# Nine 512-column bf16 matmuls per step, into a PSUM bank that nobody reads, in the first token pass of a convolution, attention and mixture kernel

## The chip, the cores and the metric

The kernel runs on all 8 cores of one Trainium2 chip. Each core works on one of eight images of 56 x 56 positions with 64 channels, and no core waits for another. The metric is the device time in microseconds of the slowest core; the time before is the median of three runs.

## What is computed

The reference has two layers. The first is a convolution block: a deformable 3x3 convolution (16 groups, each tap sampled bilinearly at an offset computed from the data), an added residual, a layer norm, and a feed-forward net with 256 hidden values and an added residual. The second is an attention that takes, for each token by itself, the 64 x 64 products of its query and key channels, then a mixture of 8 experts of which each token uses two. Cut to what matters here:

```python
y = x + dcnv3(layer_norm(x, ln1_g, ln1_b), ...)          # ends with: out @ out_w.T + out_b
h = layer_norm(y, ln2_g, ln2_b)
h = gelu(h @ fc1_w.T + fc1_b)
x = y + (h @ fc2_w.T + fc2_b)
t = to_tokens(x)
t = t + attention(_ln_t(t), Wq, bq, Wk, bk, Wv, bv)
t = t + experts(_ln_t(t), gate_w, gate_b, W1, b1, W2, b2)
```

## The kernel before, in words

One program runs per core, in four stages that follow each other: the convolution (some 1135 us), the first token pass (some 80 us), the attention, and the experts. The order of the work is written out by hand for each engine, and semaphores tie the engines together. The change touches only the first token pass, in `token_stage`.

The pass works on 7 blocks of tokens (`TILE_COLUMNS`, L72: six of 4 x 128 tokens and one of 128; `NTB` is 7). For a block b, the work goes round four engines. The names in brackets are the tiles by which the trace shows it; the trace shows each float32 matmul as two instructions, so that its counts are twice those of the program, and it calls both `tm1` and `tm2` simply `tm`.

- PE transposes the sampled values (`samp_transposes`, L1168, `tr_s`); ACT copies them out (`samp_copy`, L1400, `samp_t`); PE multiplies by the output weights (`out_projection`, L1173, `tm<-w_out`).
- DVE adds the residual (`first_sum`, L1560) and does the first part of the layer norm "h" (`norm_first`, L1524); POOL takes the power -0.5 (`rstd`, L1740, `stat`); DVE multiplies (`norm_second`, L1542, `xn`).
- PE transposes that (`h_transposes`, L1182, `tr_h`); ACT copies it out (`h_copy`); PE does the first layer (`fc1`, L1192, `fc_a`), ACT the gelu (`gelus`), PE the second layer (`fc2`, L1203, `tm<-w_fc,g`).
- DVE adds that (`second_sum`, L1567), then comes a second norm "n" in the same three parts, and PE transposes it for the attention (`n_transposes`, L1187, `tr_n`), which ACT copies out.

The blocks are in flight together. PE's loop over steps t (L1350) does, in each step, the parts of different blocks in this order, each only where its block exists:

```python
for t in range(NTB + 5):
    if 0 <= t - 2 < NTB: h_transposes(t - 2)
    if t < NTB: samp_transposes(t)
    if 0 <= t - 1 < NTB: out_projection(t - 1)
    if 0 <= t - 5 < NTB: n_transposes(t - 5)
    if 0 <= t - 2 < NTB: fc1(t - 2)
    if 0 <= t - 3 < NTB: fc2(t - 3)
    if t == NTB + 3: project(0)
```

`h_transposes(b)` waits for DVE's `xn` of block b, `out_projection(b)` for ACT's copy and for `first_sum(b - 1)`, `fc2(b)` for the two gelus of its block and for `second_sum(b - 1)`. DVE's iteration (L1694) does `first_sum` and `norm_first` "h", `second_sum` and `norm_first` "n" of a block three earlier, then both `norm_second`. Once, after the norm "n" of block 3, POOL also sets a row of ones in `nt` (L1779) before it goes on to the next `rstd`.

Behind the last steps come `project(0)` (L1212, `kq_ps` and `mix_ps`), the copies of ACT, `prepare` on DVE, the products `qd` on POOL (`diagonal`, L1758) and only then the first `scores` on PE (`s_ps`). Before the pass PE and the others wait for `MEMSETS` = 6 small fills by DVE (L1349, L1683 to L1688). In this pass, seven of the eight PSUM banks are in use.

In the text below, a step is named by its t, and T2 is the start of `h_transposes` in step 2, T3 that in step 3, and so on; T0 is the start of the pass on PE.

Of the kernel before, what the change touches and what calls it, by code (L numbers as in the profile page):

```python
# [15 lines left out]
F32 = mybir.dt.float32  # L16
F16 = mybir.dt.float16
BF16 = mybir.dt.bfloat16
# [50 lines left out]
TP, NT = 128, 4  # L69
# [3 lines left out]
NTB = len(TILE_COLUMNS)  # L73
# [16 lines left out]
def norm_number(kind, b):  # L90
    return NORMS.index((kind, b))
# [54 lines left out]
def wait(eng, sem, value):  # L146

    if isinstance(value, int) and value <= 0:
        return
    eng.wait_ge(sem, value)  # L150
# [31 lines left out]
def columns(b):  # L182

    return TILE_COLUMNS[b]


def first_column(b):
    return sum(TILE_COLUMNS[:b])
# [780 lines left out]
def token_stage(nc, d, samp_dram, out, sem, tokens_in):  # L969
    with ExitStack() as ctx:  # L970
        def sb(name, shape, dt=F32):
            return ctx.enter_context(nc.sbuf_tensor(name, shape, dt))
# [16 lines left out]
        two_ident = sb("two_ident", [TP, C])  # L989
        ones = sb("ones", [1, TP])  # L990
        half_power = sb("half_power", [TP, NT])

        u = sb("u", [TP, NCOL, C])
        nt = sb("nt", [C + 1, NCOL * TP // 16, 2, 16])
# [46 lines left out]
        pa = ExitStack()  # L1041
        tr_a = [pa.enter_context(nc.psum_tensor(n, [128, 512], F32)) for n in ("tr_s", "tr_h", "tr_n")]
        fc_a = pa.enter_context(nc.psum_tensor("fc_a", [128, 2, 512], F32))
        tm2 = pa.enter_context(nc.psum_tensor("tm2", [128, 2, NT, C], F32))
        tm1 = pa.enter_context(nc.psum_tensor("tm1", [128, 2, NT, C], F32))
        pa.close()
        pb = ExitStack()
        s_ps = pb.enter_context(nc.psum_tensor("s_ps", [128, 4, 512], F32))
# [12 lines left out]
        s_init = sem("token_zeroed")  # L1061
# [59 lines left out]
                (w_2, "w_2"), (w_2b, "w_2b"), (one_of, "c_one_of"), (two_ident, "c_two_ident"))  # L1121
        CONSTS, LATE_CONSTS = 16 * len(tokens_in.weights), 16 * len(LATE)

        MEMSETS = 6
        LNS = 4
        PRS = 6
        GATES = 8
# [24 lines left out]
        def _(pe):  # L1152
            def mm(dst, lhs, rhs, start=True, stop=True, **kw):
                return nc.tensor.matmul(dst, lhs, rhs, start=start, stop=stop, **kw)  # L1154

            def transposes(dst, src, n):
                i = mm(dst[0:C, 0:TP], src[:, 0, :], ident[:])
                for l in range(1, n):
                    i = nc.tensor.transpose(dst[0:C, l * TP:(l + 1) * TP], src[:, l, :], ident[:])
                return i  # L1160

            def pair_transposes(dst, src, b):
                m = halves(b)
                for j in range(pairs(b)):
                    i = mm(dst[0:m * C, j * TP:(j + 1) * TP], src[:, 2 * j:2 * j + m].rearrange("p l c -> p (l c)"), ident[:])
                return i

            def samp_transposes(b):  # L1168
                pe.wait_ge(s_s[b], 16)
                wait(pe, s_tsf, b)  # L1170
                pair_transposes(tr_s, s_in[:, first_column(b):first_column(b) + columns(b)], b).then_inc(s_ts, 1)

            def out_projection(b):  # L1173
                pe.wait_ge(s_tsf, b + 1)
                wait(pe, s_u1, b)
                m = halves(b) * C
                for j in range(pairs(b)):
                    i = mm(tm1[:, 0, 2 * j:2 * j + halves(b)].rearrange("p l c -> p (l c)"), samp_t[0:m, j * TP:(j + 1) * TP],
                           w_out[0:m, 0:m])
                i.then_inc(s_op, 1)  # L1180

            def h_transposes(b):  # L1182
                pe.wait_ge(s_xn, norm_number("h", b) + 1)
                wait(pe, s_thf, b)
                pair_transposes(tr_h, xn[:, 0], b).then_inc(s_th, 1)

            def n_transposes(b):  # L1187
                pe.wait_ge(s_xn, norm_number("n", b) + 1)
                wait(pe, s_nt, b)
                transposes(tr_n, xn[:, 1], columns(b)).then_inc(s_tn, 1)  # L1190

            def fc1(b):  # L1192
                pe.wait_ge(s_thf, b + 1)
                wait(pe, s_g1, 2 * b)
                n = pairs(b) * TP
                for part in range(2):
                    for h in range(halves(b)):
                        half = slice(h * C, (h + 1) * C)
                        i = mm(fc_a[:, h, part * 2 * TP:part * 2 * TP + n], w_fc1[half, part * (HID // 2):(part + 1) * (HID // 2)],
                               h_t[half, 0:n])  # L1200
                i.then_inc(s_f1, 1)

            def fc2(b):  # L1203
                pe.wait_ge(s_g1, 2 * b + 2)
                wait(pe, s_u2, b)
                for l in range(columns(b)):
                    at = slice(l // 2 * TP, (l // 2 + 1) * TP)
                    mm(tm2[:, 0, l, :], g1[:, b % 2, 0, l % 2, at], w_fc2[:, 0, :], True, False)
                    i = mm(tm2[:, 0, l, :], g1[:, b % 2, 1, l % 2, at], w_fc2[:, 1, :], False, True)
                i.then_inc(s_f2, 1)  # L1210

            def project(q):  # L1212

                if q == 0:
                    pe.wait_ge(s_late, LATE_CONSTS)
                    pe.wait_ge(s_ones, 1)
                    pe.wait_ge(s_u1, NTB)
                    pe.wait_ge(s_nt, 1)
                wait(pe, s_kqc, q)
                for k in range(units(q)):  # L1220
                    first = (q * GU + k) * 4
                    i = mm(kq_ps[:, k, :], nt[:, first:first + 4].rearrange("c r a t -> c (r a t)"), w_qkv[:, 0:2 * C])
                i.then_inc(s_kq, 1)
                wait(pe, s_at, 3 * (q - 2))
                wait(pe, s_vs, q)
                n, first = units(q) * 4, q * GU * 4
                mm(mix_ps[:, 0:n * 16], w_v[:].rearrange("c h j -> c (h j)"), nt[:, first:first + n, 0, :]).then_inc(s_vt, 1)
# [17 lines left out]
            def sums(n):  # L1245
# [4 lines left out]
                if n == 0:  # L1250
                    pe.wait_ge(s_init, MEMSETS + 2)
                pe.wait_ge(s_ex, 2 * n + 2)
# [52 lines left out]
            def gate_broadcast(k):  # L1305
# [6 lines left out]
                if k == 0:  # L1312
                    pe.wait_ge(s_init, MEMSETS + 4)
                wait(pe, s_hg, k - 1)
# [32 lines left out]

            pe.wait_ge(s_const, CONSTS)
            pe.wait_ge(s_init, MEMSETS)  # L1349
            for t in range(NTB + 5):  # L1350
                if 0 <= t - 2 < NTB:
                    h_transposes(t - 2)
                if t < NTB:
                    samp_transposes(t)
                if 0 <= t - 1 < NTB:
                    out_projection(t - 1)
                if 0 <= t - 5 < NTB:
                    n_transposes(t - 5)
                if 0 <= t - 2 < NTB:
                    fc1(t - 2)  # L1360
                if 0 <= t - 3 < NTB:
                    fc2(t - 3)
                if t == NTB + 3:
                    project(0)
            for n in range(NU):
# [30 lines left out]
        def _(act):  # L1396
# [88 lines left out]
            act.wait_ge(s_const, CONSTS)  # L1485
            act.wait_ge(s_init, MEMSETS)
            for t in range(NTB + 5):
# [30 lines left out]
        def _(dve):  # L1518
            V = nc.vector
# [162 lines left out]

            V.memset(ones[:], 1.0).then_inc(s_init, 1)  # L1683
            V.memset(half_power[:], -0.5).then_inc(s_init, 1)
            V.memset(vst[:], 0.0).then_inc(s_init, 1)
            V.memset(g_b[:], 0.0).then_inc(s_init, 1)
            V.memset(x_in[UT:TP, NCOL - 1], 0.0).then_inc(s_init, 1)
            V.memset(s_in[UT:TP, NCOL - 1], 0.0).then_inc(s_init, 1)  # L1688
            dve.wait_ge(s_init, MEMSETS)
            for h in range(2):  # L1690
# [48 lines left out]
        def _(pool):  # L1739
# [26 lines left out]

            pool.wait_ge(s_init, MEMSETS)
            pool.wait_ge(s_const, CONSTS)
# [18 lines left out]
def build(nc, d, out):  # L1787
    samp_dram = nc.dram_tensor("samp_dram", (TOKENS, C), F32, kind="Internal").ap()
    with ExitStack() as ctx:
        def sem(name):  # L1790
            return ctx.enter_context(nc.semaphore(name))

        tokens_in = TokenInputs(nc, ctx, sem)
        conv_stage(nc, d, samp_dram, sem, tokens_in)
        token_stage(nc, d, samp_dram, out, sem, tokens_in)
# [58 lines left out]
```

## Time and profile before

| what | us |
|---|---|
| median of 3 runs (lowest, highest) | 1535.89 (1532.42, 1535.9) |
| the profiled execution's own time | 1534.78 |
| its span on the slowest core, core 6 | 1532.6 |
| spans of the eight cores | 1524.1 to 1532.6 |
| PE busy on core 6 | 1406.3 (92%) |
| DVE busy | 1295.3 (85%) |
| ACT busy | 1069.8 (70%) |
| POOL busy | 768.2 (50%) |

The profile is of one execution, on its slowest core. PE is TensorE's matmul, PEld its weight loads, which can lie beside matmuls. PEclk is the share of full clock that TensorE was granted: 1.00 is 2.4 GHz and 0.50 is 1.2 GHz, and a stretch in between held both. A bracket behind a row of the timeline gives the idle time of that engine just before it and which instruction ended the idleness. What the pass costs is the time from its first matmul to the first `s_ps`.

### The profile page before, as it was taken

What the parts mean: (1) busy time and instruction counts of PE and PEld (TensorE: products, weight loads), DVE (VectorE), ACT (ScalarE), POOL (GpSimd) and SP (SyncE); (2) the same over time, 40 slices, a digit from 0 to 9 for tenths busy, and PEclk for the clock granted to TensorE, in tenths of its full rate; (3) what the DMA queues carried; (4) which work ended last, traced back from release to release, by engine and by line L of the source; (5) the groups of instructions that cost most, each with busy time, mean ns of one, the idle gap of its engine ahead of it and who ended that gap; (6) DMA issues with size and microseconds to landing.
All of it is one profiled execution on the core that took longest, in us unless ns stands there. A gap on an engine that the chain in (4) does not pass through costs nothing. (4 is left out here: it accounts for less than half of the span.)

```text
span 1532.6 us, 28866 instructions; the slowest of 8 cores (1524.1 to 1532.6 us)
## 1 busy us (share of the span) xinstructions
PE 1406.3 (92%) x10244; PEld 1144.0 (75%) x10244; DVE 1295.3 (85%) x4268; ACT 1069.8 (70%) x1647; POOL 768.2 (50%) x871
## 2 busy tenths in 40 slices
PE   4898999999999999999999999999967799996998
PEld 2698888899988998999899998999966533322333
DVE  6699998999899998999899999999976478885653
ACT  2587778787877887788877787788823377762543
POOL 3778886887778644544455445544423333320000
PEclk9999999999999999999999999999988599995998
DMA  1100000000000000000000000000010000000000
GB/s 51 43 1 1 12 5 1 1 10 4 5 1 2 13 8 2 1 10 11 1 1 9 5 8 1 10 10 2 1 38 1 0 1 1 1 1 0 5 7 11
DMA packets 23659, 11.44 MB, mean 7 GB/s; under 512 B 19185, under 2 KB 23115, under 8 KB 23511
## 3 DMA queue, kind: packets, MB, share of 16 engines
q1 hardware_dynamic: 23516, 9.61, 2.4%
q8 instruction: 81, 1.33, 0.4%
q14 instruction: 62, 0.51, 0.1%
HBM read 4.99 MB, written 1.61 MB: 4 GB/s over the span
## 5 line engine op out<-in xcount | busy, mean ns | idle before, releaser
L503 PEld LDWEIGHTS t_ps<-tab,hx 112*124 112x124 f32 (+1 forms) x7200 | 930.9, 190 | 85.0 <-DVE acc L844 59.5
L503 PE MATMUL t_ps<-tab,hx 112*124 112x116 f32 (+1 forms) x7200 | 953.5, 273 | 37.4 <-DVE acc L844 35.6
L614 ACT ACTIVATE ab<-ring,hat_bias 112x496 f32<-112x496 f32 (+1 forms) x1008 | 628.6, 633 | 214.5 <-PE ring L492 211.3
L844 DVE CUSTOM_DVE_ANT_0 t_ps<-t_ps,hy 124x261 f32<-124x261 f32 (+1 forms) x1600 | 634.9, 456 | 63.0 <-PE t_ps L503 62.8
L492 PE MATMUL ring<-stk,sel 108*112 108x496 f16 (+1 forms) x1008 | 361.4, 359 | 6.1 <-ACT ab L614 3.3
L885 POOL TENSOR_TENSOR dy<-iota_y,py 128x522 f32<-128x522 f32 x224 | 224.2, 1001 | 237.9 <-DVE hx L798 237.9
L798 DVE TENSOR_SCALAR hx<-ab 112x1488 f32<-112x1488 f32 (+1 forms) x336 | 329.5, 981 | 9.6 <-POOL hy L906 7.0
L906 POOL TENSOR_TENSOR hy<-dy,mask 128x522 f32<-128x522 f32 x224 | 212.8, 971 | 169.5 <-DVE hx L798 162.1
L844 DVE DVE_READ_ACCUMULATOR2_ANT acc<- 124x1 f32 (+1 forms) x1600 | 219.8, 137 | 0.0
L492 PEld LDWEIGHTS ring<-stk,sel 108*112 108x112 f16 x1008 | 133.9, 133 | 12.5 <-ACT ab L614 9.6
L1398 ACT ACTIVATE e<-s_ps 128x1024 f32<-128x1024 f32 x98 | 95.0, 1021 | 42.4 <-PE s_ps L1154 42.4
L603 ACT ACTIVATE dy<-dy 128x1044 f32<-128x1044 f32 (+1 forms) x112 | 109.4, 977 | 2.1
L599 ACT ACTIVATE dy<-dy 128x1044 f32<-128x1044 f32 (+1 forms) x112 | 108.9, 972 | 0.0
L1763 POOL TENSOR_TENSOR qd<-zq,slot 128x512 f32<-128x512 f32 x49 | 49.6, 1042 | 113.0 <-DVE zq L1588 113.0
L934 POOL TENSOR_TENSOR x<-x,tap_product 64x224 f32<-64x224 f32 x96 | 93.4, 973 | 7.5
L1743 POOL TENSOR_TENSOR stat<-stat,half_power 128x4 f32<-128x4 f32 (+1 forms) x21 | 20.2, 963 | 143.0 <-DVE stat L1540 143.0
L1154 PE MATMUL s_ps<-qd,kst 32*128 32x512 f32 x392 | 75.9, 659 | 14.4 <-POOL qd L1763 13.0
L1672 DVE TENSOR_TENSOR he<-he,gb_ps 128x512 f32<-128x512 f32 (+1 forms) x56 | 35.2, 629 | 50.8 <-PE gb_ps L1154 49.4
L1398 ACT ACTIVATE he<-fc_c,w_1b 128x512 f32<-128x512 f32 (+1 forms) x56 | 34.1, 638 | 56.3 <-PE fc_c L1154 56.2
L895 POOL TENSOR_TENSOR samp<-acc,zeros 128x16 f32<-128x16 f32 x113 | 67.4, 597 | 6.9 <-DVE acc L844 5.8
L931 POOL TENSOR_TENSOR tap_product<-xpad,dw_taps 64x224 f32<-64x224 f32 x96 | 67.2, 700 | 4.3
L1154 PEld LDWEIGHTS s_ps<-qd,kst 32*128 32x128 f32 x392 | 23.2, 188 | 60.1 <-issue 35.8
(168 smaller groups left out, 1055.9 us busy)
## 6 DMA issues: line engine op xcount, KB each, us to landing
stk<-xfr SPq DMA_DIRECT2D x84, 34.9 KB
sel<-in_c_sel_dram SPq DMA_DIRECT2D x1, 850.5 KB
x_in<-in_x_dram SPq DMA_DIRECT2D x6, 128.0 KB, 2.6
s_in<-samp_dram SPq DMA_DIRECT2D x6, 128.0 KB, 2.9
out_dram<-o_sb SPq DMA_DIRECT2D x6, 128.0 KB, 2.0
w<-in_w_dram SPq DMA_DIRECT2D x1, 512.0 KB
samp_dram<-samp SPq DMA_DIRECT2D x4, 124.0 KB
x_in<-in_x_dram SPq DMA_DIRECT2D x2, 224.0 KB, 5.4
```

The lines of the kernel that those rows point to most:

```text
L492: nc.tensor.matmul(bank(t, "px", g, p)[0:KH, 0:n], sel[:, j % CH, :], stk[:, j // CH, 0:n], start=True, stop=True).then_inc(s_fill, 1)
L503: i = nc.tensor.matmul(t_ps[0:m, n % 2, p, 0:YC], hx[:, g % 2, first:first + m], tab[:, g * YC:(g + 1) * YC], start=True, stop=True)
L599: nc.scalar.activation(dy_of(u), dy_of(u), ACT.Abs).then_inc(s_da, 1)
L603: nc.scalar.activation(dy_of(u), dy_of(u), ACT.Relu, scale=-1.0, bias=1.0).then_inc(s_dr, 1)
L614: nc.scalar.activation(ab[:, v % 2, p, 0:n], bank(t, "px", g, p)[0:KH, 0:n], ACT.Abs, bias=hat_bias[:, 0:1]).then_inc(s_free, 1)
L798: V.tensor_scalar(hx[:, (g + 1) % 2].rearrange("q (p n) -> q p n", n=TB)[:, points, 0:n], ab[:, (ahead(t, g) - 1) % 2, points, 0:n], 1.0, ...
L844: i = V.tensor_tensor_reduce(out=tv, in0=tv, in1=hy[0:m, g % 2, l], scale=1.0, scalar=0.0, op0=ALU.mult, op1=ALU.add, accum_out=acc[0:m, g ...
L885: i = Q.tensor_tensor(dy_of(u)[:, at], iota_y[0:LT, :].unsqueeze(1).unsqueeze(1).to_broadcast([LT, n, P, RY]), of_block(py, u)[:, at], ALU ...
L906: i = Q.tensor_tensor(hy[:, u % 2, at], dy_of(u)[:, at], of_block(mask, u)[:, at], ALU.mult)
L934: Q.tensor_tensor(dst, dst, over_tokens(vec[:, 2:3]) if k == 0 else product, ALU.add).then_inc(s_tap, 1)
L1154: return nc.tensor.matmul(dst, lhs, rhs, start=start, stop=stop, **kw)
L1398: return nc.scalar.activation(dst, src, f, **kw)
```

## The change

PE gets a function `keep_busy` of three matmuls, each with 128 columns of a bf16 tile `filler` (all ones) as its weights and the whole 128 x 512 tile as what streams. They write the eighth PSUM bank, named `spare`, which nobody reads. The function is called three times in each of the steps 0 to 9: ahead of `out_projection`, ahead of `fc1`, and at the end of the step, so nine matmuls per step and 90 in all. DVE fills the tile at the start of the stage, a seventh fill that all engines wait for.

```diff
+        filler = sb("filler", [TP, 512], BF16)
...
         tm1 = pa.enter_context(nc.psum_tensor("tm1", [128, 2, NT, C], F32))
+        spare = pa.enter_context(nc.psum_tensor("spare", [128, 512], F32))
         pa.close()
...
-        MEMSETS = 6
+        MEMSETS = 7
+        FILLERS = 3
...
+            def keep_busy():
+                for _ in range(FILLERS):
+                    mm(spare[:], filler[:, 0:TP], filler[:])
+
             for t in range(NTB + 5):
                 if 0 <= t - 2 < NTB:
                     h_transposes(t - 2)
                 if t < NTB:
                     samp_transposes(t)
+                if t < NTB + 3:
+                    keep_busy()
                 if 0 <= t - 1 < NTB:
                     out_projection(t - 1)
                 if 0 <= t - 5 < NTB:
                     n_transposes(t - 5)
+                if t < NTB + 3:
+                    keep_busy()
                 if 0 <= t - 2 < NTB:
                     fc1(t - 2)
                 if 0 <= t - 3 < NTB:
                     fc2(t - 3)
+                if t < NTB + 3:
+                    keep_busy()
                 if t == NTB + 3:
                     project(0)
...
             V.memset(half_power[:], -0.5).then_inc(s_init, 1)
+            V.memset(filler[:], 1.0).then_inc(s_init, 1)
```

PE's order at the start of the pass, steps 0 and 1 and the first instruction of step 2, before (each row is line, operation, output and inputs, size and count in the program):

```order
L1154 MATMUL tr_s<-ident,s_in 128x128 x4
L1154 MATMUL tm<-w_out,samp_t 128x128 x2
L1154 MATMUL tr_h<-ident,xn 128x128 x2
L1154 MATMUL tr_s<-ident,s_in 128x128 x2
L1154 MATMUL tm<-w_out,samp_t 128x128 x2
```

The same place now:

```order
L1157 MATMUL tr_s<-ident,s_in 128x128 x2
L1157 MATMUL spare<-filler 128x512 x9
L1157 MATMUL tr_s<-ident,s_in 128x128 x2
L1157 MATMUL spare<-filler 128x512 x3
L1157 MATMUL tm<-w_out,samp_t 128x128 x2
L1157 MATMUL spare<-filler 128x512 x6
L1157 MATMUL tr_h<-ident,xn 128x128 x2
L1157 MATMUL tr_s<-ident,s_in 128x128 x2
```

Twelve of the new matmuls now stand ahead of the first `tm`, and six behind it, ahead of `tr_h`.

PE's order in step 6, a step in which every part but one tile of `tr_s` is present, before:

```order
L1154 MATMUL tr_h<-ident,xn 128x128 x2
L1154 MATMUL tr_s<-ident,s_in 64x128
L1154 MATMUL tm<-w_out,samp_t 128x128 x2
L1154 MATMUL tr_n<-ident,xn 64x128
L1159 MATMUL tr_n<-ident,xn 64x128 x3
L1154 MATMUL fc_a<-h_t,w_fc 128x256 x4
L1154 MATMUL tm<-w_fc,g 128x64 x8
```

The same step now:

```order
L1157 MATMUL tr_h<-ident,xn 128x128 x2
L1157 MATMUL tr_s<-ident,s_in 64x128
L1157 MATMUL spare<-filler 128x512 x3
L1157 MATMUL tm<-w_out,samp_t 128x128 x2
L1157 MATMUL tr_n<-ident,xn 64x128
L1162 MATMUL tr_n<-ident,xn 64x128 x3
L1157 MATMUL spare<-filler 128x512 x3
L1157 MATMUL fc_a<-h_t,w_fc 128x256 x4
L1157 MATMUL tm<-w_fc,g 128x64 x8
L1157 MATMUL spare<-filler 128x512 x3
```

Three stand between `tr_s` and `tm<-w_out`, three behind the `tr_n` and three at the end of the step; nothing else on PE has moved.

## Rows read from the trace of the kernel before

**Rows 1.** Stretches of core 6: length, busy time by engine, granted clock, DMA share, GB/s

```profile
1179.00:1186.40 7.40, 5.56 (x39) 4.23 (x39) 5.64 (x14) 3.12 (x5) 2.92 (x4) 0.96 0.00 0
1186.40:1195.20 8.80, 8.78 (x36) 6.75 (x36) 4.45 (x15) 2.84 (x4) 4.62 (x5) 0.50 0.00 0
...
1219.00:1225.00 6.00, 5.98 (x26) 3.26 (x26) 0.31 (x1) 3.77 (x7) 0.00 (x0) 0.50 0.00 0
```

**Rows 2.** PE's timeline on core 6: start, length, line, tiles, count, idle before

```profile
1139.63 1.19 PE L1154 MATMUL tr_s<-ident,s_in 128*128 128x128 f32 x4 [7.33 <-DVE s_in L1688]
1141.47 1.19 PE L1154 MATMUL tr_s<-ident,s_in 128*128 128x128 f32 x4 [0.65 <-ACT samp_t L1398]
...
1148.14 1.22 PE L1154 MATMUL tr_h<-ident,xn 128*128 128x128 f32 x4 [4.62 <-DVE xn L1558]
...
1163.22 0.71 PE L1154 MATMUL tr_h<-ident,xn 128*128 128x128 f32 x4 [1.62 <-DVE xn L1558]
...
1170.47 1.22 PE L1154 MATMUL tr_h<-ident,xn 128*128 128x128 f32 x4
1171.49 1.06 PE L1154 MATMUL tr_s<-ident,s_in 128*128 128x128 f32 x4
1172.34 1.06 PE L1154 MATMUL tm<-w_out,samp_t 128*128 128x128 f32 x4
1173.33 0.69 PE L1154 MATMUL tr_n<-ident,xn 128*64 128x128 f32 x2
...
1179.06 0.71 PE L1154 MATMUL tr_h<-ident,xn 128*128 128x128 f32 x4 [0.72 <-DVE xn L1558]
...
1186.42 1.23 PE L1154 MATMUL tr_h<-ident,xn 128*128 128x128 f32 x4 [0.71 <-DVE xn L1558]
...
1195.20 0.69 PE L1154 MATMUL tr_h<-ident,xn 128*64 128x128 f32 x2
...
1201.78 0.69 PE L1154 MATMUL tr_n<-ident,xn 128*64 128x128 f32 x2
...
1205.94 0.69 PE L1154 MATMUL tr_n<-ident,xn 128*64 128x128 f32 x2 [1.94 <-DVE xn L1558]
...
1209.89 0.69 PE L1154 MATMUL tr_n<-ident,xn 128*64 128x128 f32 x2
1219.02 2.09 PE L1154 MATMUL s_ps<-qd,kst 32*128 32x512 f32 x8 [8.44 <-POOL qd L1763]
```

**Rows 3.** Half microseconds of core 6 in which the granted clock turned, same columns

```profile
1151.50:1152.00 0.50, 0.50 (x6) 0.39 (x5) 0.45 (x2) 0.48 (x2) 0.00 (x0) 0.81 0.00 0
1155.00:1155.50 0.50, 0.00 (x0) 0.00 (x0) 0.50 (x1) 0.00 (x0) 0.50 (x2) 0.60 0.00 0
```

**Rows 4.** PE's timeline on core 5, whose clock was full at these places

```profile
1162.27 0.71 PE L1154 MATMUL tr_h<-ident,xn 128*128 128x128 f32 x4 [0.40 <-DVE xn L1558]
...
1163.80 1.13 PE L1154 MATMUL fc_a<-h_t,w_fc 64*128 64x256 f32 x8
...
1185.97 0.71 PE L1154 MATMUL tr_h<-ident,xn 128*128 128x128 f32 x4 [0.71 <-DVE xn L1558]
```

**Rows 5.** An f16 matmul of 496 columns in the convolution, what follows it, its weight load

```profile
600.27 0.37 PE L492 MATMUL ring<-stk,sel 108*112 108x496 f16 x1
600.48 0.80 PE L503 MATMUL t_ps<-tab,hx 112*124 112x116 f32 x6
...
600.17 0.13 PEld L492 LDWEIGHTS ring<-stk,sel 108*112 108x112 f16 x1
```

**Rows 6.** DVE's timeline on core 6: the largest fill at the start

```profile
1138.29 0.91 DVE L1685 MEMSET vst<- 128x1024 f32 x1 [0.16 <-issue]
```

**Rows 7.** DVE on core 6: `second_sum` of block 5, and what it waited for

```profile
1201.88 0.42 DVE L1571 TENSOR_TENSOR u<-ub,tm 128x256 f32<-128x256 f32 x1 [1.55 <-PE tm L1154]
```

**Rows 8.** Core 5: DVE's `second_sum` of blocks 3 and 5, and POOL's fill

```profile
1188.51 0.42 DVE L1571 TENSOR_TENSOR u<-ub,tm 128x256 f32<-128x256 f32 x1
...
1199.11 0.41 DVE L1571 TENSOR_TENSOR u<-ub,tm 128x256 f32<-128x256 f32 x1
...
1192.12 5.42 POOL L1779 MEMSET nt<- 1x6400 f32 x1
```

## The prediction

> **What bounds the kernel now.** I first read the table of the spans, since the slowest core is the metric, and then asked for the timeline of PE on that core in the pass that is changed. From T0 at 1139.63 to the first `s_ps` at 1219.02 it takes 79.4 us [rows 2], 5% of the span. So whatever nine matmuls per step do, they do it within these 79 us; a change of 0.3% of the kernel's time (4.6 us, about what a measurement of this kernel can tell from no change) would be 6% of the pass.
>
> Then the stretches of the pass. In the 7.4 us of step 6 PE is busy for 5.56 us at a granted clock of 0.96; the 8.8 us of step 7 it is busy throughout, at 0.50, so at 1.2 GHz [rows 1]. The same three groups of matmuls (`tr_h`, `tr_s`, `tm`) take 1173.33 - 1170.47 = 2.86 us there [rows 2] and 1163.80 - 1162.27 = 1.53 us on core 5 at full clock [rows 4], a factor of 0.535. So two kinds of bound alternate. At full clock a step is bound by a round trip: `tr_h`, `tr_s`, `tm<-w_out`, the sums and norm of DVE, then the next `tr_h`, with the idle bracket `<-DVE xn` of 0.7 us in the rows of 1179.06 and 1186.42 [rows 2]. At 1.2 GHz PE itself is the bound, as in step 7.
>
> The clock turned several times. It rose to full in the half microsecond from 1151.5, some 3.4 us after PE had begun to work without a gap at 1148.14 [rows 2, 3]. It fell in that from 1155.0, with PE at 0.00 busy [rows 3]. It was low all through step 7 although PE had no gap there [rows 1].
>
> **What the change does, part by part.** It moves nothing; it adds 90 matmuls on PE and one fill on DVE.
>
> The price of one new matmul. An f16 matmul of 496 columns in the convolution starts at 600.27 and the next one at 600.48, so 0.21 us at full clock; its weight load of 0.13 us started at 600.17, ahead of it, and the 0.21 us hold none for it [rows 5]. For 512 columns that gives 0.217 us, so 0.65 us for three and 1.95 us for nine; at half the clock 0.43, 1.3 and 3.9 us. The lower end is this; the upper end is 0.21 + 0.13 = 0.34 us at full clock, with the load standing bare. I take the lower one, since it is the nearest in kind and carries no wait between its neighbours, and neither do the three of a group.
>
> The Trainium skill, "TensorE: Matmul & The Clock Gate", section "The mechanism" of its Part 3, says that a weight load overlaps a matmul in flight only when it goes to other rows of the array. By that rule the new ones, all on 128 rows, would pay their load each; the rows of the convolution speak against it, with 108 and 112 rows. It is the second rival below.
>
> The fill: 1024 float32 columns take DVE 0.91 us [rows 6]; 512 of bf16 are a quarter of the bytes and half of the elements, so 0.23 to 0.46 us, and every engine waits for it: **+0.3 us**.
>
> Up to T2. Now nine of the new matmuls stand ahead of the second `tr_s` and three more ahead of the first `tm`. All 12 lie on the path: the sum and norm of block 0 wait for that `tm`. They cover the 0.65 us of idleness ahead of 1141.47 [rows 2] and 0.2 us of a pipeline's end. At 1.2 GHz: 12 x 0.43 - 0.85 = 4.3 us. If the clock rises 3.4 us after T0, as it did after 1148.14, the first 5.6 cost 2.4 us and the others 1.4 us, and `tr_s` and `tm` gain 0.85: 3.8 - 0.85 - 0.85 = 2.1 us. I take the middle, **+3.2 us**. The six behind the `tm` fall into the 4.62 us in which PE waits for `xn` [rows 2].
>
> T2 to T4, 15.08 us before (1148.14 to 1163.22 [rows 2], two steps of 7.54 at 1.2 GHz on the path). In step 2, three of the nine lie on the round trip, those ahead of `tm`. PE idles for 2.0 to 3.3 us ahead of T2, and I take the clock as fallen there, as it fell in 1155.0 to 1155.5 [rows 3]: 7.54 + 1.3 = 8.84. From there on PE has dense work and I take full clock: step 3 is 7.54 - 1.33 + 0.65 = 6.86. Together 15.7: **+0.6 us**.
>
> T4 to T7, 23.20 us before (7.25, 8.59 and 7.36 [rows 2]). At full clock each is 7.25 or 7.36 plus the 0.65 on the round trip, so 7.9, 7.9 and 8.0. PE's own work is 5.56 [rows 1] + 1.95 = 7.5 us and fits, with the other six matmuls in its idle time. Together 23.8: **+0.6 us**. So in a step that already had full clock the change costs 0.65, and what it saves is in a step that had not.
>
> T7 to `second_sum` of block 5: 15.46 us before (1186.42 [rows 2] to 1201.88 [rows 7], where DVE waited 1.55 us for PE). At full clock another wait is late next: POOL's 5.42 us fill of `nt`, behind which the norm "n" of block 4 stands. On core 5, at full clock, `second_sum` of block 3 comes 1188.51 - 1185.97 = 2.54 us after T7 and that of block 5 another 10.60 us later [rows 4, 8]. With 0.65 for the three ahead of `tm`: 13.8 us. PE's steps 7 and 8 took 8.78 and 6.58 us at 1.2 GHz (1186.42, 1195.20, 1201.78 [rows 2]), so 8.2 us at full clock, and with 15 of the new ones ahead of the last `tm` 11.5: they fit. **-1.7 us**.
>
> From there to the `tr_n` of block 5 it was 4.06 us of DVE and POOL [rows 2, 7], which hold the nine in step 9 (1.95 us) beside one `tr_n` and the short `fc2` of block 6: 0. The last piece, `tr_n` to the end of the last `tr_n`, ran from 1205.94 to 1209.89 + 0.69 at 1.2 GHz, 4.64 us [rows 2]; at full clock it is 2.5: **-2.1 us**. After it PE idles for 8.44 us as before, and the attention starts at 0.50 as before [rows 1, 2].
>
> **The sum**: 0.3 + 3.2 + 0.6 + 0.6 - 1.7 - 2.1 = +0.9 us. Against the profiled execution's 1534.78 this is 1535.7; the median of the runs is 1.1 above it, so I forecast 1536.8. The ends: with 2.1 up to T2 and step 2 at full clock as well (2.0 less), -2.2 us; with 4.3 up to T2 and the last piece at 1.2 GHz, +4.1 us.
>
> **The rivals.**
> First, slower: the clock isn't held, and the added matmuls make PE the bound of a full step. This decides from the first full step that PE does at 1.2 GHz: step 7 has 8.78 us of work there [rows 1, 2], with `tr_s` (0.85, 1172.34 - 1171.49 [rows 2]) and a full `tm` (0.4 more) it is 10.0, and with 3.9 for the nine it is 13.9 us in place of 7.9: +6.0 us for each such step. One of them gives 1542.8. All through: 4.6 up to T2; 8.8 + 12.6 in place of 15.1 up to T4 (step 3 lacks the 1.3 us of `tr_n`), +6.3; 12.6 + 13.9 + 13.5 in place of 23.2 up to T7, +16.8; 8.78 and 6.58 with 15 more, +6.4; and in step 9 nine and the next `tr_n` where 4.06 us were enough, about +3. That is 37 us, 1573. For it: step 7 was busy all along at 0.50, so busy alone is not enough. Against it: the clock rose at 1151.5 behind gapless work, and the nine close PE's gaps. I give 0.12 to one or two such steps and 0.03 to all: this is also the case in which the change does not do what keeping PE busy could do.
>
> Second, slower: the weight loads stand bare, 0.13 us for each. Up to T2 this is 12 x 0.13 = 1.6, in steps 2 and 3 0.4 each, in the next three PE becomes the bound with 5.56 + 1.95 + 1.17 = 8.7 us, 0.7 each, and 0.4 in step 7: 4.9 us, with the 0.9 above 1541.7. Against it are rows 5. 0.06.
>
> Third, faster: the clock is full from early in step 0 and is still full when the attention starts, whose first 6 us are now at 0.50 [rows 1]; from -2.2 us another 2.8 are saved (0.465 of 6.0), 1530.9. Against it: 8.44 us of idleness lie ahead of `s_ps` and no new matmul does. 0.05.
>
> **How the numbers follow.** The forecast has 0.74 and lies within 0.3% of no change. Faster by over 0.3%: 0.05. Slower by over 0.3%: 0.12 + 0.03 + 0.06 = 0.21. The range goes from 1533.0, near the forecast's low end, to 1544.0, one step at 1.2 GHz and a little more; it leaves out the third rival, two or more such steps and little else.
>
> **What would show it.** In the new profile: 90 (or a few less) `spare` matmuls spaced 0.22 us at full clock; T2 some 11.7 us after T0 in place of 8.5; a granted clock near 1.00 from step 3 to the last `tr_n`; steps 4 to 6 of 7.9 to 8.0 us with a small wait for `xn` left; `second_sum` of block 5 at 13.8 us from T7, behind POOL's fill; and from T0 to `s_ps` some 80 us. It is wrong if steps 4 to 8 hold stretches at 0.50, if the spacing is 0.34, or if PE no longer waits for DVE in a full step.

## The result and the profile after

The changed kernel takes 1536.86 us (median of 20 runs, from 1535.46) beside 1534.80 us for the kernel before (median of 20 runs, from 1531.6). The ratio is 1.0015 with a 95% interval of 1.0008 to 1.0022: about 2 us slower, and less than the 0.3% that I had named. In a few executions of any kernel the cores of one half of the chip are slower at a lower granted clock; the ratios and the averages over cores leave these out, the medians don't (128 columns would have 1536.8 us without them, in place of 1538.2). The profiled execution has a span of 1534.5 us on its slowest core, core 7, and the others lie between 1531.5 and 1534.2.

First PE's timeline on core 7 of the changed kernel, cut to the starts of steps and the new matmuls (start, length, line, tiles, count, idle before):

```profile
1141.63 1.19 PE L1157 MATMUL tr_s<-ident,s_in 128*128 128x128 f32 x4 [7.87 <-DVE s_in L1702]
1142.61 4.05 PE L1157 MATMUL spare<-filler 128*128 128x512 bf16 x9
1146.45 0.66 PE L1157 MATMUL tr_s<-ident,s_in 128*128 128x128 f32 x4
...
1152.83 0.74 PE L1157 MATMUL tr_h<-ident,xn 128*128 128x128 f32 x4 [3.33 <-DVE xn L1571]
...
1168.03 0.71 PE L1157 MATMUL tr_h<-ident,xn 128*128 128x128 f32 x4 [0.32 <-DVE xn L1571]
...
1169.02 0.81 PE L1157 MATMUL spare<-filler 128*128 128x512 bf16 x3
1169.67 0.61 PE L1157 MATMUL tm<-w_out,samp_t 128*128 128x128 f32 x4
...
1181.14 1.97 PE L1157 MATMUL tm<-w_fc,g 128*128 128x64 f32 x16 [0.44 <-DVE u L1584]
1182.94 0.81 PE L1157 MATMUL spare<-filler 128*128 128x512 bf16 x3
1183.82 0.71 PE L1157 MATMUL tr_h<-ident,xn 128*128 128x128 f32 x4
...
1186.74 0.81 PE L1157 MATMUL spare<-filler 128*128 128x512 bf16 x3
1187.48 1.13 PE L1157 MATMUL fc_a<-h_t,w_fc 64*128 64x256 f32 x8
...
1191.74 0.71 PE L1157 MATMUL tr_h<-ident,xn 128*128 128x128 f32 x4
...
1209.50 0.43 PE L1157 MATMUL tr_n<-ident,xn 128*64 128x128 f32 x2 [1.34 <-DVE xn L1571]
...
1211.80 0.69 PE L1157 MATMUL tr_n<-ident,xn 128*64 128x128 f32 x2
1220.93 2.09 PE L1157 MATMUL s_ps<-qd,kst 32*128 32x512 f32 x8 [8.44 <-POOL qd L1777]
```

Read against [rows 2]: three new matmuls take 1169.67 - 1169.02 = 0.65 us. T2 comes 11.20 us after T0, where it was 8.51. The pass, from 1141.63 to 1220.93, takes 79.3 us, where it was 79.4. Steps 5 to 7 start at `tr_h` without an idle bracket, as the rows of T6 and T7 (1183.82 and 1191.74) show; what that means is worked out further down.

Then stretches of the same core (length, busy time and count of PE, PEld, DVE, ACT, POOL, granted clock, DMA share, GB/s), cut where the clock turned:

```profile
1156.80:1211.40 54.60, 48.05 (x315) 32.28 (x313) 36.28 (x90) 20.52 (x32) 24.93 (x24) 1.00 0.00 1
1211.40:1228.50 17.10, 8.66 (x34) 3.76 (x36) 4.83 (x13) 7.99 (x16) 4.06 (x5) 0.50 0.00 1
1228.50:1385.50 157.00, 144.30 (x968) 47.95 (x960) 124.18 (x204) 113.39 (x151) 46.54 (x46) 1.00 0.00 1
1385.50:1416.20 30.70, 21.46 (x61) 9.75 (x61) 18.60 (x58) 9.94 (x15) 2.01 (x2) 0.50 0.00 0
```

On this core the clock is at 2.4 GHz for the 54.6 us from step 2 until just before the last `tr_n`; before, it was at 1.2 GHz for the whole of step 7 [rows 1]. The granted clock over the whole pass, from T0 to the first `s_ps`, rose from 0.60 to 0.70 on the eight cores (mean 0.64) to 0.86 to 0.91 (mean 0.90). One core of the eight was not held throughout: on core 1 the clock fell twice in the steps, for 3.4 us each. This is the second time, around T5:

```profile
1173.60:1177.00 3.40, 3.40 (x13) 2.27 (x12) 1.01 (x4) 0.56 (x1) 1.32 (x2) 0.50 0.00 0
```

The fourth row of core 7 is the opening of the experts, 30.7 us at 1.2 GHz. Before, that opening looked otherwise on five of the eight cores; this is core 0 of the kernel before:

```profile
1384.10:1404.60 20.50, 9.02 (x37) 6.09 (x37) 13.55 (x39) 4.51 (x8) 2.80 (x3) 0.50 0.00 0
1404.60:1408.00 3.40, 3.40 (x14) 1.23 (x14) 2.67 (x8) 1.27 (x2) 0.00 (x0) 1.00 0.00 0
1408.00:1411.40 3.40, 3.40 (x11) 1.32 (x11) 1.99 (x5) 1.53 (x2) 0.00 (x0) 0.50 0.00 0
1411.40:1483.00 71.60, 69.75 (x293) 27.70 (x293) 44.85 (x124) 38.12 (x59) 3.57 (x4) 1.00 0.03 7
```

There the clock was up for 3.4 us at 1404.6 and again, for 71.6 us, from 1411.4, while on core 7 after the change it is low until 1416.2. So I took five marks on every core of every profiled execution: the first `tr_s`, the first and the last `s_ps`, the first `gb_ps`, and the end. The means over the eight cores, in us, with two columns from the timed runs beside them: the average of all cores' spans, and the median of the time, which goes by the slowest core and is some 2 us above its span:

| kernel | first `tr_s` at | the pass | first to last `s_ps` | to first `gb_ps` | experts | average core | median time |
|---|---|---|---|---|---|---|---|
| before | 1140.5 | 79.5 | 157.3 | 23.8 | 128.5 | 1528.2 | 1534.8 |
| the change | 1140.9 | 79.0 | 158.3 | 23.7 | 131.3 | 1533.0 | 1536.9 |
| fill only | 1140.7 | 78.4 | 157.3 | 23.8 | 126.6 | 1528.9 | 1536.8 |
| no lead | 1141.4 | 77.4 | 158.0 | 23.8 | 131.0 | 1530.9 | 1536.4 |
| six off the path | 1140.7 | 72.9 | 158.8 | 24.0 | 125.5 | 1522.0 | 1528.0 |
| 128 columns | 1141.0 | 78.8 | 157.3 | 23.8 | 127.7 | 1529.6 | 1538.2 |
| zeros | 1140.6 | 78.9 | 158.2 | 23.7 | 131.0 | 1532.4 | 1536.4 |
| delay 0.91 | 1140.5 | 79.1 | 158.2 | 23.7 | 130.2 | 1531.9 | 1536.5 |
| delay 1.8 | 1140.7 | 81.7 | 159.1 | 23.8 | 128.1 | 1532.5 | 1539.0 |
| delay 3.5 | 1140.4 | 83.1 | 157.6 | 23.7 | 130.5 | 1535.0 | 1540.9 |
| six, 50 at the experts | 1140.8 | 72.9 | 158.7 | 22.8 | 131.5 | 1526.4 | 1534.9 |
| six, 34 at the attention | 1141.2 | 73.3 | 154.9 | 23.7 | 130.9 | 1523.4 | 1529.0 |
| six, both gaps | 1140.8 | 73.5 | 155.1 | 22.1 | 126.4 | 1517.4 | 1523.7 |
| six, both gaps, more | 1140.8 | 72.8 | 154.9 | 22.1 | 125.9 | 1518.0 | 1523.6 |

The stage columns are of one execution each, the medians of 5 to 20, the average core of 5 to 18 (before: of 62, made beside the experiments). Neither of the two stages behind the pass was touched in the first ten rows. Still, `s_ps` takes near 156.7 or near 159.2 us on nearly every core, and the experts 124.5, 126.5, 127.4, 130.2 or 133.2. In the change the time from the first `s_ps` to the end is 312.9 to 313.6 us on all eight cores; before it was near 307.6 on five, 310.5 on one and 313.6 on two.

The lengths follow the granted clock. These are the experts of the kernel before on cores 1, 0 and 7, the same instructions each time:

```profile
1405.31:1529.80 124.49, 118.72 (x494) 48.76 (x493) 67.95 (x190) 60.59 (x99) 3.57 (x4) 0.95 0.03 7
1402.13:1529.60 127.47, 121.70 (x494) 49.94 (x493) 68.04 (x190) 60.80 (x99) 3.57 (x4) 0.93 0.03 7
1397.89:1531.10 133.21, 127.41 (x494) 51.16 (x493) 68.06 (x190) 60.75 (x99) 3.57 (x4) 0.88 0.03 7
```

From 0.95 to 0.88 of full clock the stage gets 8.7 us longer, all of it in PE's busy time (118.72 to 127.41).

### The profile page after: what moved, and what is told of

The parts are those of the page before. It is cut to its first block and busy times, and to the rows that moved or that the text cites. A ratio compares the mean times of both kernels' runs of the same rounds, so it can differ in the third digit from the quotient of the medians.

```text
span 1534.5 us, 29047 instructions; the slowest of 8 cores (1531.5 to 1534.5 us)
## 1 busy us (share of the span) xinstructions
PE 1413.0 (92%) x10334; PEld 1140.4 (74%) x10334; DVE 1298.0 (85%) x4269; ACT 1071.0 (70%) x1647; POOL 768.1 (50%) x871
```

## The experiments

**Fill only.** The 90 matmuls are taken out, the tile, its fill and the seventh wait stay; the output is unaffected.

```diff
-                if t < NTB + 3:
-                    keep_busy()
...
             V.memset(filler[:], 1.0).then_inc(s_init, 1)
```

> The change with all 90 spare matmuls taken out again and only the seventh fill of DVE and the wait for it kept. Both theories expect the first matmul of the pass 0.3 to 0.5 us later and the clock in the pass as before (mean length over the cores 79.5 us). If the matmuls cause the 2 us of the change, this runs within 1 us of the kernel before. If merely shifting the later stages by half a microsecond is enough to change how they meet the clock, the attention (156.7 or 159.2 us) or the experts (124.5 to 133.2 us) change their length on many cores and the time moves by 1 us or more.

1536.79 us, ratio 1.0011 (1.0002 to 1.0020): 1.8 us over the kernel before, by the medians, with nothing left of the matmuls. (From here on, medians are set against executions of the kernel before made beside each experiment, with medians of 1534.96, 1534.62 and 1534.72.) A delay of half a microsecond thus comes out as 0.3 to 3 us. The stage lengths of its one profile do not show this cost: only core 6, with 133.3 us for the experts, is long. The time, which is the slowest core's, is as late as in the change, but the average core isn't: it takes 1528.9 us beside 1528.2, where the change has 1533.0. So the matmuls aren't needed for a loss of 2 us in the metric, but they make most of the 4.8 us by which the average core got longer.

**Delays.** In the kernel before, a fill of k x 1024 columns stands on the chain from the pass to the attention (k = 1, 2, 4; nobody reads `pad`).

```diff
+        pad = sb("pad", [TP, 1024])
...
                 dve.wait_ge(s_kqc, q + 1)
+                if q == 0:
+                    V.memset(pad[:], 0.0)
```

> The kernel before with one more fill of 1024 float32 columns on DVE (0.91 us) between the copy of kq and the first reduction, on the chain from the pass to the attention. If later stages only follow, the time grows by 0.9 us. If their length depends on where they meet the turns of the clock, the attention and the experts take other lengths on many cores and the time grows by clearly more or less than 0.9.

> The same with 2048 columns, 1.8 us. If later stages only follow, +1.8 us over the kernel before. If their length depends on where they meet the turns of the clock, another amount than 1.8, and not twice that of the fill of 1024 columns.

> The kernel before with a fill of 4096 columns (3.6 us) on the chain to the attention; 0.91 us gave +1.5 and 1.8 us gave +4.0. If the excess over the delay grows with it, +6 us or more. If it depends on where the later stages meet the turns of the clock, it need not grow: +3 to +5 us, less than 2 us over its own length, in spite of twice the delay.

0.91 us gave +1.5 us by the medians (ratio 1.0015, 1.0006 to 1.0024: 0.9 to 3.7 us), which is still in keeping with 0.9. 1.8 us gave +4.0 (1.0030, 1.0019 to 1.0040: 2.9 to 6.1), which is more than itself. The longest, 3.47 us in its trace, gave +6.2 (1.0035, 1.0022 to 1.0049: 3.4 to 7.5). That is just over the bound that I had set for an excess that grows, and the interval reaches to both sides of it, so this third one doesn't decide between the two: the excess is 0.6, 2.2 and 2.7 us by the medians, and only in the second case does the interval exclude the delay's own length. The average core shows it more clearly: it takes 3.7, 4.3 and 7.3 us more than the one of the kernel before beside it. So a delay ahead of the attention isn't simply handed on.

**No lead.** The 12 matmuls ahead of the first `out_projection` are out, 78 stay.

```diff
-                if t < NTB + 3:
+                if 2 <= t < NTB + 3:
                     keep_busy()
                 if 0 <= t - 1 < NTB:
                     out_projection(t - 1)
...
-                if t < NTB + 3:
+                if 1 <= t < NTB + 3:
                     keep_busy()
```

> The change without the 12 spare matmuls that stand ahead of the first out_projection (nine in step 0, three in step 1); 78 are left. By the term of the prediction the path up to T2 gets 2.1 to 3.2 us shorter: T2 comes 8.5 us after T0 and the pass takes 76 to 77 us on average in place of 79.0, with steps 4 to 6 at 7.9 still. Together with the kernel that has six per step it splits the 6 us of the pass into what stands ahead of the first out_projection and what the three per step on the round trip cost (3.3 to 3.9 us). The time lies between 1528 and 1536 us.

1536.38 us, ratio 1.0008 (1.0000 to 1.0017), just outside the 1528 to 1536 that I had expected. T2 is back at 8.5 us after T0, 2.2 us earlier than the 10.7 us that the change has on average over the cores. The pass is only 1.6 us shorter, 77.4 us in place of the expected 76 to 77: on six of eight cores the clock now fell once more, on core 0 of this kernel (same columns as above):

```profile
1157.10:1174.20 17.10, 14.15 (x99) 10.06 (x98) 9.61 (x22) 5.93 (x11) 7.49 (x9) 1.00 0.01 1
1174.20:1177.60 3.40, 3.40 (x14) 2.39 (x12) 1.07 (x4) 0.56 (x1) 1.40 (x2) 0.50 0.00 0
1177.60:1211.70 34.10, 31.14 (x202) 20.66 (x200) 24.41 (x62) 12.67 (x19) 16.00 (x14) 1.00 0.00 1
```

That is 3.4 us around T5 with PE busy all the time at 1.2 GHz, the first rival in small: steps 4 and 5 of this core take 17.1 us, where core 3 of this kernel, held throughout, takes 15.8.

**Six off the path.** Only the groups ahead of `fc1` and at the end of each step stay, from step 1 on: 54 matmuls.

```diff
                     samp_transposes(t)
-                if t < NTB + 3:
-                    keep_busy()
                 if 0 <= t - 1 < NTB:
                     out_projection(t - 1)
...
-                if t < NTB + 3:
+                if 1 <= t < NTB + 3:
                     keep_busy()
```

> Only the six matmuls per step that stand ahead of fc1 and at the end of the step are kept, from step 1 on; none in step 0 and none ahead of out_projection. Leaves 54 of the 90. By the working of the prediction the 12 on the path up to T2 (2 to 3 us) and three per step on the round trip (0.65 us each in steps 3 to 7, 1.3 in step 2) go, and the clock stays full from step 3 on: the pass takes 72 to 73.5 us on every core in place of 79.0, steps 4 to 6 take 7.25 to 7.36. If the later stages were indifferent the time would be 5 to 6 us under that of the change, some 1531 us. The rival: with six the clock falls again in some steps and the pass takes 75 us or more.

1528.04 us, ratio 0.9955 (0.9942 to 0.9967): 6.9 us faster than the kernel before. The pass takes 72.9 us on average, inside the forecast of 72 to 73.5 us, though not on every core (71.5 to 73.9). On core 3, steps 4 to 6 take 7.26, 7.25 and 7.37 us, from the rows of `tr_h`. On core 0 the last steps run as this row says:

```profile
1171.60:1198.90 27.30, 24.13 (x162) 16.55 (x162) 21.28 (x51) 10.73 (x17) 14.52 (x12) 1.00 0.00 1
```

With six the clock isn't held quite as well: on six of the eight cores it fell for 3.4 us around T5, on core 0 until the start of this row, and steps 4 and 5 take 15.8 us there in place of core 3's 14.5. So the rival that I had named came in part, but the pass stayed well under its 75 us. It was the place of the matmuls that cost the gain: of the 6.1 us between 79.0 and 72.9, 2.2 stood ahead of T2, and the rest is what the groups ahead of `tm` put on the round trip, less what the falls cost here.

**128 columns.** The change with a quarter of the columns.

```diff
-                    mm(spare[:], filler[:, 0:TP], filler[:])
+                    mm(spare[:, 0:TP], filler[:, 0:TP], filler[:, 0:TP])
```

> The change with 128 columns in place of 512 in each of the 90 spare matmuls, so a quarter of their time: 0.06 us each at full clock by the row of the 496 columns, nine on a step 0.5 us. If it is gaplessness alone that holds the clock, nothing is held, as the gaps of PE stay: the clock falls in steps 4 to 8 as in the kernel before and the pass takes 79 to 81 us. If a little work per gap is enough, it takes 74 us or less, since only 0.2 us per step and 0.7 us up to T2 lie on the path, and the time is 1530 us or less.

Only part of it is held. On core 0:

```profile
1163.50:1180.60 17.10, 13.34 (x116) 11.43 (x114) 11.86 (x29) 6.71 (x11) 8.68 (x11) 1.00 0.01 2
1180.60:1187.40 6.80, 6.65 (x29) 4.63 (x29) 3.66 (x11) 1.85 (x3) 1.81 (x2) 0.50 0.00 0
```

The clock still falls in the steps, for 6.8 us here. Over the pass the granted clock is 0.75 in the mean of the cores (0.71 to 0.78), between the 0.64 of the kernel before and the 0.90 of the change, and the pass takes 78.8 us. The time is unclear: 1538.16 us by the median, ratio 1.0014 (0.9988 to 1.0040).

**Zeros.** The change with the tile filled with zeros.

```diff
-            V.memset(filler[:], 1.0).then_inc(s_init, 1)
+            V.memset(filler[:], 0.0).then_inc(s_init, 1)
```

> The change with the tile of the spare matmuls filled with zeros in place of ones. If the granted clock follows that PE is at work and not what it multiplies, the clock in the pass is full from some 1155 us to 1212 us as in the change and the time is that of the change within 1 us, 1536 to 1538 us. If it follows the data, the pass holds long stretches at 0.50, steps of up to 13.9 us, and takes 90 us or more.

1536.41 us, ratio 1.0005 (0.9984 to 1.0026), and the same clock, on core 0:

```profile
1156.50:1211.10 54.60, 47.94 (x314) 32.20 (x313) 36.46 (x90) 20.48 (x32) 24.76 (x24) 1.00 0.00 1
```

So ones and zeros hold the clock alike.

**Gaps behind the pass.** To the kernel with six, more spare matmuls are added in PE's gaps in the two later stages, written to a bank of `s_ps` while nobody needs it.

```diff
+            def fill_gap(k):
+                for _ in range(k):
+                    mm(s_ps[:, 3, :], filler[:, 0:TP], filler[:])
...
+            fill_gap(34)
             for n in range(NU):
...
             permute(NG - 2)
+            fill_gap(24)
             permute(NG - 1)
...
                     if e == W_AT and c + 1 < NTB:
+                        if c + 1 == 0:
+                            fill_gap(26)
                         gate_transposes(c + 1)
```

The first has only the 24 and 26, at the opening of the experts; the second has all three; the third only the 34 ahead of the first scores; the fourth has all three, with 27 and 33.

> The kernel with the six off the path, and 50 more spare matmuls in the two gaps of PE at the opening of the experts (24 ahead of the last permute, 26 ahead of the first gate_transposes). In the rows of the change PE is at 1.2 GHz from 1385.5 to 1416.2 us, of which it works without a gap from 1397.6. If that stretch is bound by PE and the matmuls hold the clock, its 18.6 us shrink by some 8 us: the experts from the first gb_ps to the end take 123 to 125 us on every core in place of 124.5 to 133.3, and the slowest core, which is one of 133, ends 5 to 8 us earlier: 1520 to 1524 us. If another engine binds as soon as the clock is full (ACT's gelus or DVE), less than 2 us.

> As the last, and 34 more in the 8.44 us gap ahead of the first scores. If the attention's first 7.5 to 10.7 us at 1.2 GHz are bound by PE, the attention takes 154 to 155 us on every core in place of 156.7 to 159.3, and the time is another 2 to 4 us lower. If the 34 matmuls run at 1.2 GHz they take 14.6 us and delay the scores by 6 us, and the time is that much higher.

> The kernel with the six off the path and only the 34 matmuls ahead of the first scores; the fourth corner beside none, the experts' 50 alone, and both. If the two gaps add up, the 34 alone give the difference between both and the 50 alone, 11 us under 1528: 1517 us. If the 50 at the experts' opening help only where the attention was at full clock from its start, the time is 1526 us or so, attention 154.7 us, the experts 124 to 133 as without them.

> Both gaps, with 27 and 33 in place of 24 and 26 at the experts' opening, which closes the 0.7 and 1.8 us that PE still idles there. If it is those idle stretches that let the clock fall at 1391 to 1399 us, it stays full through the opening and the time is 2 to 6 us under that of both, 1518 to 1521 us. If the clock falls on the narrow work that follows them (fc_c and misc), the same as both within 2 us.

The four corners are 1528.0 (none), 1534.9 (experts, ratio 1.0010, 0.9999 to 1.0022), 1529.0 (attention, 0.9958, 0.9944 to 0.9973) and 1523.7 (both, 0.9930, 0.9917 to 0.9943). They don't add up, and the times that I had expected of them were wrong: 1520 to 1524 for the experts' 50, 2 to 4 us below that for both, and 1517 or 1526 for the 34 alone. The 50 at the experts alone lose all of the 6.9 us. PE's timeline and two stretches on its core 7:

```profile
1387.66 5.77 PE L1157 MATMUL s_ps<-filler 128*128 128x512 bf16 x26
1395.24 0.40 PE L1157 MATMUL misc<-ident_b,g_b 128*32 128x128 bf16 x4 [1.80 <-DVE g_b L1681]
1395.57 1.66 PE L1157 MATMUL fc_c<-nt_c,w 64*128 64x256 f32 x8
```

```profile
1368.80:1395.90 27.10, 22.93 (x142) 9.57 (x144) 21.40 (x50) 6.66 (x9) 2.16 (x3) 1.00 0.00 1
1396.00:1413.10 17.10, 17.10 (x45) 6.30 (x41) 8.37 (x26) 9.00 (x13) 1.01 (x1) 0.50 0.00 0
1413.10:1426.80 13.70, 13.24 (x56) 5.21 (x56) 8.62 (x21) 5.74 (x10) 1.01 (x1) 1.00 0.00 1
1426.80:1430.20 3.40, 3.40 (x11) 1.21 (x9) 0.70 (x2) 0.00 (x0) 0.00 (x0) 0.51 0.00 0
```

The gaps themselves were held, up to 1395.9. Then the clock fell as the dense part began: 17.1 us with PE busy for 17.1 at 1.2 GHz, and another fall behind it. Why the clock falls there, no run shows. The 34 ahead of the scores did what they should, `s_ps` takes 154.7 us on seven of eight cores, 3.9 us less on average; but the experts took 5.4 us more on average and gave it all back. Core 4 of the kernel with the 34 alone:

```profile
1204.00:1379.00 175.00, 160.07 (x1049) 55.57 (x1049) 130.81 (x224) 122.21 (x166) 51.59 (x52) 1.00 0.00 1
1379.00:1409.70 30.70, 21.66 (x61) 9.74 (x61) 18.61 (x58) 9.93 (x15) 2.01 (x2) 0.50 0.00 1
```

175 us at full clock, and then 30.7 us at 1.2 GHz in the experts' opening, as in the change. Only with both kinds is the loss held down, here on core 6 of the kernel with all three:

```profile
1201.80:1393.00 191.20, 176.84 (x1140) 64.18 (x1139) 143.22 (x262) 127.85 (x176) 53.15 (x53) 1.00 0.00 1
1393.00:1399.80 6.80, 6.80 (x14) 1.86 (x13) 3.31 (x8) 2.08 (x3) 0.00 (x0) 0.50 0.01 2
```

The fourth, with the gaps filled to their ends, is the same within the noise: 1523.55 us, ratio 0.9924 (0.9910 to 0.9938). So the remaining fall at 1393 to 1400 isn't from the idle 0.7 and 1.8 us; it comes in the experts' own work behind them. Both are 11 us faster than the kernel before and 13 than the change.

## Why the prediction was right, and where it was not

The forecast was 1536.8 us, no change within 0.3%, and 1536.86 was measured. That the two agree to a tenth is luck: the forecast was +0.9 us on a base of 1535.89, the median of three runs, and what came was +2.1 us on a base of 1534.80, the median of twenty. On the better base the same sum would have given 1535.7. The terms, for the slowest cores of both (6 before, 7 after):

- **The price of one**: 0.65 us for three, as forecast. The weight loads of 98 ns each are hidden within that, so the second rival (loads standing bare) didn't come.
- **The fill** was taken at 0.3 us within 0.23 to 0.46; its instruction took 0.48 us, and PE's wait ahead of T0 grew from 7.33 to 7.87. By these rows it goes by elements and not by bytes.
- **Up to T2**: +3.2 forecast, +2.69 on core 7 and +2.2 on average over the cores. The clock rose at 1143 to 1147 us, 2.9 to 4.9 us after T0, on core 7 only as the nine ended. The average lies at the lower end of my two cases (2.1), core 7 between it and the middle that I took.
- **T2 to T4**: 15.7 forecast, 15.20 measured (1152.83 to 1168.03); step 2 took 8.34 us in place of 8.84, step 3 the 6.86 forecast. **T4 to T7**: 23.8 forecast, 23.71 measured.
- **T7 to `second_sum` of block 5**: 13.8 forecast, 13.71 measured. The next late wait was the one named, POOL's fill. DVE and POOL of the same core:

```profile
1194.86 0.42 DVE L1584 TENSOR_TENSOR u<-ub,tm 128x256 f32<-128x256 f32 x1
...
1205.45 0.41 DVE L1584 TENSOR_TENSOR u<-ub,tm 128x256 f32<-128x256 f32 x1
```

```profile
1198.46 5.43 POOL L1793 MEMSET nt<- 1x6400 f32 x1
```

- **To `tr_n` of block 5**: 4.05 us, unchanged. **The last piece** was to give 2.1 us and gave 1.65: the clock fell at 1211.4, before the last `tr_n` was through.

The terms from T0 to `s_ps` sum to -0.1 us where I had +0.6, and with the fill to +0.4 where I had +0.9.

In a full step, I wrote, PE's other six lie in its idle time and a small wait for `xn` is left, and the lack of that wait would show me wrong. No bracket shows it, but it is there. DVE writes the `xn` that T6 waits for, and then the one of T7:

```profile
1183.34 0.42 DVE L1571 TENSOR_TENSOR xn<-xc,stat 128x256 f32<-128x256 f32 x1
...
1191.26 0.42 DVE L1571 TENSOR_TENSOR xn<-xc,stat 128x256 f32<-128x256 f32 x1
```

They end at 1183.76 and 1191.68, and `tr_h` starts 0.06 us behind each, at 1183.82 and 1191.74. PE's instruction behind three new matmuls can start 0.74 us after the first of them (1186.74 to 1187.48), and `tr_h` starts 0.88 us after (1182.94 to 1183.82). So PE waits 0.14 us for `xn`, hidden under the modelled end of the matmul before it, and 0.44 us for `u` ahead of `fc2`. The round trip still sets the step, as forecast, with less than 0.6 us of room left on PE.

The step that missed is the end of the sum: it stopped at `s_ps`, as though the stages behind it did not care when they start. They do. In the one profiled execution of each, the pass got 0.5 us shorter on average, and what follows it got 3.7 us longer (`s_ps` 1.0, the experts 2.8, between them -0.1). In the timed runs the average core takes 1533.0 us in place of 1528.2. The kernel with only the fill shows 1.8 us of loss with no spare matmul at all, and the 34 matmuls at the attention show 3.9 us gained and 5.4 lost in the next stage.

Of these 4.8 us of the average core only some 2 reach the metric, since it goes by the slowest core, and before, a long core was nearly always among the eight. In the profiled execution before, two cores had the long later stages; after the change all eight have them. Over the timed runs the slowest core's span is 1533.0 us before and 1534.8 after (means of 62 and 18), so the slowest is 4.8 us above the average core before and only 1.8 after. Between the slowest cores of the two profiles, 6 and 7, every stage from T0 on agrees within 0.1 us, and the 1.9 us between their spans is in the start of the pass, which varies from 1139.6 to 1141.9 over the cores in the kernel before too. How much of the 2 us the fill alone makes, through its 0.54 us and what they shift, isn't separated: it has 1.8 us in its own run, with an interval of 0.3 to 3.1.

Of the rivals, the first (slower by a step at 1.2 GHz) came in small: on core 1 of the change two falls of 3.4 us lengthened step 3 from 6.86 to 8.00 us and steps 4 and 5 from 15.8 to 17.0, about 1.2 us each and not the 6.0 that I had priced for a whole step, and the pass took 80.5 us there; where the lead was taken out, six cores had such a fall. The third (faster, with a full clock at the attention's start) needed matmuls of its own there, and then gave nothing without those at the experts.

## What to carry to other kernels

Work whose result nobody reads can hold TensorE's clock and pay for itself, but only in time in which PE waits anyway: the same matmuls ahead of an operation on the round trip cost what they gained, and moved off it they gave 6.9 us. A gain is to be followed to the end of the kernel, since later stages can give it back, as their length follows the granted clock in them; here 3.9 us won in one stage were lost in the next until that one had its gaps filled too. For a metric that is the slowest of eight cores, look at the stage lengths of all eight and at the average core: here it lost 4.8 us where the metric lost 2, and a fill of half a microsecond alone moved the metric by 1.8 and the average core by 0.7.

## What the runs showed of the hardware that I had not expected

- Untouched stages take one of a few lengths (`s_ps` 156.7 or 159.2 us, the experts mostly 124.5, 126.5, 127.4, 130.2 or 133.2), and the lower the granted clock in them, the longer: the experts 124.5 us at 0.95 and 133.2 at 0.88.
- With nine matmuls of 512 columns in each step the clock was at 1.00 for 54.6 us on core 7, and over the pass at 0.90 in the mean of the cores; with nine of 128 columns it was at 0.75, and without them at 0.64. Zeros held it as ones did. At the opening of the experts, in the kernel with 50 there, it stayed at 0.50 on core 7 for 17.1 us in which PE was busy for 17.10.
- DVE's fill of 512 bf16 columns took 0.48 us and that of 1024 float32 columns 0.91: nearly the same per element.
